# Where the expert tiles of the second layer stand among its attention rows

**Profiler page.** One profiled execution on the slowest core, in us unless ns is written; L12 is line 12 of the kernel. 1 busy time (PEld: TensorE's weight loads), 2 busy tenths in 40 slices (PEclk: granted clock), 3 DMA queues, 4 the chain that ended last, 5 costly groups with the idle time before them and its releaser, 6 DMA issues. The chain is left out here.

```text
span 2306.8 us, 41492 instructions
## 1 busy us (share of the span) xinstructions
PE 1673.7 (73%) x14712; PEld 969.8 (42%) x14712; DVE 1443.0 (63%) x2712; ACT 1051.7 (46%) x2312; POOL 934.1 (40%) x1022
## 2 busy tenths in 40 slices
PE   2737877768898997776777775713689997766883
PEld 2613433435566664433343443411234446654331
DVE  4477776666685676686697784424976653323673
ACT  3314345435555555445545546320345653334653
POOL 2103676661323224444545536430047721114565
PEclk9558888988999999988988977755678989987776
DMA  9712132225555562324424323325012237774333
GB/s 258 221 43 64 53 93 75 88 68 170 160 175 155 156 183 83 104 78 125 125 73 137 108 76 96 99 83 189 22 47 82 74 104 236 230 209 133 97 100 91
DMA packets 259654, 274.57 MB, mean 119 GB/s; under 512 B 29452, under 2 KB 221116, under 8 KB 256284
## 3 DMA queue, kind: packets, MB, share of 16 engines
q1 hardware_dynamic: 194896, 199.22, 29.5%
q0 software_dynamic: 21984, 51.94, 7.6%
q10 hardware_dynamic: 42572, 20.76, 3.2%
HBM read 163.88 MB, written 105.58 MB: 117 GB/s over the span
## 5 line engine op out<-in xcount | busy, mean ns | idle before, releaser
L1110 DVE TENSOR_REDUCE row_max_first<-bank_first 128x1 f32<-128x512 f32 (+3 forms) x704 | 400.7, 631 | 111.2 <-PE bank_first L615 109.1
L826 ACT ACTIVATE probs_first<-bank_first 128x512 f32<-128x512 f32 x640 | 334.8, 608 | 132.8 <-PE bank_first L666 74.4
L610 PE MATMUL bank_first<-k_first,q_first 64*128 64x128 bf16 (+3 forms) x1024 | 147.1, 341 | 153.4 <-DVE row_max_first L1110 83.5
L1981 DVE TENSOR_REDUCE row_max_second<-bank_second 128x1 f32<-128x512 f32 (+3 forms) x352 | 201.9, 633 | 62.0 <-PE bank_second L1705 58.8
L1849 ACT ACTIVATE probs_second<-bank_second 128x512 f32<-128x512 f32 x320 | 170.9, 601 | 87.1 <-PE bank_second L1756 84.4
L1915 POOL DMA_INDIRECT expert_in<-normed_second,slot_id_second x128 | 123.6, 966 | 175.7 <-DVE expert_id_second L2069 134.2
L638 PE MATMUL bank_first<-q_first,k_first 64*128 64x512 bf16 (+3 forms) x1024 | 134.8, 328 | 69.5 <-DMA q_first<-max_first 26.1
L694 PE MATMUL out_first<-probs_first,v_first 128*32 128x512 f32 (+3 forms) x2048 | 180.5, 500 | 4.3 <-ACT probs_first L826 4.2
L1931 POOL DMA_INDIRECT late_second<-expert_out,slot_id_second x128 | 125.9, 984 | 67.4 <-issue 38.1
L968 POOL DMA_INDIRECT expert_in<-normed_first,slot_id_first x128 | 128.5, 1004 | 40.3 <-issue 40.0
L1027 POOL DMA_INDIRECT late_first<-expert_out,slot_id_first x128 | 126.3, 987 | 40.1 <-issue 39.5
(11 more groups left out here) (296 smaller groups left out, 3699.6 us busy)
## 6 DMA issues: line engine op xcount, KB each, us to landing
normed_second<-in_moe_w SPq DMA_DIRECT2D x144, 192.0 KB, 2.8
normed_first<-in_moe_w SPq DMA_DIRECT2D x136, 192.0 KB, 2.8
qk_first<-parts_first SPq DMA_DIRECT2D x32, 384.0 KB
q_first<-qk_first SPq DMA_DIRECT2D x96, 128.0 KB
k_first<-qk_first SPq DMA_DIRECT2D x96, 128.0 KB
expert_in<-zeros_first ACTq DMA_DIRECT2D x16, 640.0 KB, 3.9
normed_second<-expert_in SPq DMA_DIRECT2D x36, 256.0 KB, 3.4
expert_out<-late_second POOLq DMA_DIRECT2D x36, 256.0 KB, 3.7
```

Of the source, the lines that this page charges most:

```text
L610: pe.matmul(dst[half][:, c, 0:(i + 1) * P], q[rows, j0 + c, i * P:(i + 1) * P], k[rows, j0 + c, 0:(i + 1) * P], start=(c == 0), stop=False)
L826: act.activation(probs[:, (5 * g + u) % UNITS, half, :], back[use].tile[:], ACT.Exp).then_inc(back[use].taken, 1)
L1110: dve.tensor_reduce(row_max[:, i, h0:h0 + heads], src[:, :, 0:(i + 1) * P], AX.X, ALU.max)\
L1981: dve.tensor_reduce(row_max[:, i, h0:h0 + heads], src[:, :, 0:(i + 1) * P], AX.X, ALU.max)\
```

**Old kernel.**

| what | value |
|---|---|
| time, median of three runs | 2306.88 us |
| the profiled execution, and its span | 2308.68 us, 2306.8 us |
| start of the first and of the last scatter on GpSimd | 1695.1 us, 1859.3 us |
| SyncE's issues of one row's `stacks` | 1868.5 to 1878.3 us |
| first and last expert number read by SyncE for a quad | 1878.8 us, 2091.9 us |
| exponentials (ACT, L1849) in 1735 to 1880 us | 120, of 20 a row |
| 1730 to 1780 us: PE busy, granted clock, DMA | 49.47 of 50 us, 0.90, 81 GB/s |
| 1930 to 1980 us: PE busy, granted clock, DMA | 39.03 of 50 us, 0.93, 236 GB/s |
| 2130 to 2180 us: PE busy, granted clock, DMA | 43.48 of 50 us, 0.70, 95 GB/s |

**Reference program.**

```python
x = x + s * g                                   # end of the first layer
xn = _layernorm(x, axis=-1)
s = _L1_attn_ref(xn, Wq, Wk, Wv, Wo, scale)     # causal attention of each of the 16 rows
g = _silu(_L1_ffn_ref(xn, router_w, gate_w, up_w, down_w))
x = x + s * g

# inside _L1_ffn_ref
w, idx = lax.top_k(probs, K)                    # K = 2 of 16 experts
xe = x_pad[dispatch]                            # tokens sorted by expert
hidden = silu(einsum(xe, gate_w)) * einsum(xe, up_w)
out = einsum(hidden, down_w) * wbuf
combined = zeros.at[dispatch].add(out)          # back to the tokens
```

**Change tried.**

`EXTRAS2` gives the slots of the expert steps: scatters from the first number on, quads from the second, combining from the third. The quads now stand in slots 7, 8, 9 and 10, nine in each, in place of all 36 in slot 10. The 16 scatter steps stand in slots 2 to 6 in place of 2 to 9; GpSimd has nothing else between them, so the order of its own work stays as it was. Combining still begins in slot 11.

```diff
-EXTRAS2 = (2, 10, 11)
+EXTRAS2 = (2, 7, 11)
```

**After the run.** New time over old: 1.0077, so slower.

| what | before | after |
|---|---|---|
| median of six runs each | 2309.94 us | 2326.22 us |
| lowest to highest | 2303.62 to 2313.86 us | 2317.29 to 2335.53 us |
| span of the profiled execution | 2306.8 us | 2322.5 us |
| first and last scatter start | 1695.1, 1859.3 us | 1691.3, 1855.1 us |
| first and last expert number read by SyncE | 1878.8, 2091.9 us | 1857.8, 2105.8 us |

The ratio of after to before is 1.0077, with a 95% interval of 1.0045 to 1.0108: the kernel became slower by 16 us. What stands behind the quads kept its length (216.7 us beside 214.9), so the time was lost ahead of the last quad.

The account below looks back on a forecast made before the run. TensorE (236 us, some 245 for all quads) and SyncE's issuing (239 us) bound slots 7 to 10: about 255 us against 288, gain 33; a wait of about 53 us ends the quads 22 us later: 2329 us, 2306 to 2356.

Parts of the forecast that it names:

- Slot 7 begins for SyncE at about 1805 us, from 24.2 us a row: Start of slot 7 in SyncE's queue: 1878 - 73 = about 1805 us, with attention rows of 24.2 us each.
- The wait ends between 1850 and 1863 us; with other engines idle a scatter may come nearer to 1.0 us: Head of slot 7: SyncE waits for all scatters, 45 to 58 us, about 53; the last lands about 1863 us or earlier.
- the hope of faster scatters: GpSimd: the last 42 scatters may go nearer to 1.0 us each, not 1.30, and end about 1850 us.
- Everything stops behind that wait: Slot 7: quad 0's first load holds SyncE's queue and the row's own loads; TensorE stops soon after, at the first expert tile.
- Slots 7 to 10 take about 255 us, at least 245; SyncE needs 239 of it, 5.3 a quad and 12 a row: Slots 7 to 10: about 255 us against 288 before; SyncE needs 36 times 5.3 plus about 12 a row, 239 us.
- The step from 239 to 255: Slots 7 to 10: from SyncE's need of 239 us to the forecast length of about 255 us.
- TensorE needs 236 us of the same stretch: Slots 7 to 10: quad work of about 140 us plus four rows of 24 us, 236 us on TensorE.
- the floor of 245 us: Slots 7 to 10 can't be shorter than about 245 us, given TensorE's some 245 and SyncE's 239 us.
- The gain from the mixing is 33 us: Slots 7 to 10: overlapping quads with attention rows takes about 255 us against 288, a gain of 33 us, at most 43.
- The clock after the pause can only be guessed: Granted clock, 0.90 before this stretch and 0.70 after the quads, unknown after the pause; lower, it lengthens slots nearly full on TensorE.

**Why the time went where it did.**

**The main cause.** The kernel became slower by 16 us (2309.94 to 2326.22) because the first load of the quads (groups of four expert tiles) now stands at the head of slot 7, about 50 us before the scatters that it needs are done. SyncE serves its queue in order, so this one wait held the queue from 1805.3 to 1857.3 us, the attention row's own loads with it, and TensorE stood 48.8 us at its first expert tile. That outweighs what the overlap of quads and attention wins. The two halves were measured apart. With half of the scatters left out, so that nothing waited for them, the same placement took 2277.4 us: 33 us less than before, and 49 less than with the standstill (leaving out those scatters alone changed nothing, 2312.1 beside 2310.3). With the quads left in slot 10 and only the wait put at the head of slot 7, the kernel took 2360.3 us, 50 us more. By medians that is 50 - 33 = 17 us, and 16 were measured. By the ratios it is 42 - 33 = 9 us, where 18 were measured (0.77% of 2310); the spread of the run with the wait alone, 31 to 53 us, covers that.

**The forecast was slower by 22 us, 2329 us, and 2326.2 came.** Its steps:

- *Slot 7 begins for SyncE at about 1805 us, from 24.2 us a row:* right. The queue stopped at 1805.3.
- *The wait ends between 1850 and 1863 us; with other engines idle a scatter may come nearer to 1.0 us:* the wait of about 53 us was right (52.0), the hope of faster scatters was not. From the first start to the last the 128 took 163.8 us, beside 164.2 before, although TensorE, VectorE and ScalarE stood still for the last 40 us. The 0.34 us between two scatters isn't waiting for those engines. The landing was put at 4 us after the last start; SyncE went on 2.2 us after it.
- *Everything stops behind that wait:* right. TensorE was busy 1.35 of 50 us. The standstill alone cost 50 us by the medians (42 by the ratio), and no higher clock or slack made it good in the profiled execution.
- *Slots 7 to 10 take about 255 us, at least 245; SyncE needs 239 of it, 5.3 a quad and 12 a row:* 249.5 us from the first load to the end of the last. The quads held the queue 193.0 us (5.4 each), what it serves for the attention rows 42.4 (`stacks`, the loads of queries and keys, 10.8 us each time, and `max_load`, the loads of the row maxima, 2.5), and it stood 14.1 us between these. The row's share was mis-sized: about 13 us with the waits for landed stores in it, not 12, but the last row's `stacks` stand behind the last quad, so four rows come to 42 and not 48. The 14 us of standing had no term. The step from 239 to 255 was given no reason; it covered them.
- *TensorE needs 236 us of the same stretch:* too high. It was busy 209 of 250 us. The stretch held 3.75 rows and not four; and the row's matmuls (86 us of the record by themselves, 23 a row) and the quads' (136 us) overlap by 13 us. SyncE's queue was serving for 235 of 249.5 us, TensorE was busy for 209: the queue was the nearer limit, and of the two reasons for the floor of 245 us only SyncE's holds.
- *The gain from the mixing is 33 us:* 33 us, measured alone. That the two agree so closely is in part luck. In the forecast's own unit, slots 7 to 10, it was 288 - 250 = 38 us, and in the profiled execution without the standstill 6 us went again behind the quads (221.1 beside 214.9 us). Nothing was changed there; the same stretch took 220.6 us in the run with the wait alone.
- *The clock after the pause can only be guessed:* it did not matter. It was 0.55 in the pause, 0.70 in the 10 us after and 1.00 in the next 30, and the 250 us of slots 7 to 10 ran at 0.90, beside 0.92 for the quads before. The Trainium skill, "TensorE: Matmul & The Clock Gate", section "Part 1: The HAM clock gate (the "warmup" mystery)", has the throttled state as the default, which activity releases. The trace agrees: the low level in the pause, the high one soon after work came back.

So the quads end 14 us later than before and not 22: the wait ended 3 us earlier than in the sum (1857 beside 1860), and slots 7 to 10 were 5 to 6 us shorter (249.5 beside 255). Behind the quads 2 us came on top, where nothing was forecast. That 2329 is within 3 us of the measured 2326.2 is luck in part: it was counted from 2306.9 us, and the kernel before has a median of 2309.9 over six runs.

**What a smaller step shows.** With the quads in slots 9 and 10, where SyncE arrives 4 us before the scatters are done, the kernel took 2305.4 us, ratio 0.9979 (0.9958 to 1.0001), where 2298 had been expected. The standstill is nearly gone, but from the first quad load to the last the queue takes 230.4 us, beside 214.7 with all quads in slot 10: 13.7 us more for one more row, 2.6 more for the quads. Against the 24.2 us of a row alone, that leaves 8.5 us of gain, less 3.6 of waiting: about 5.

**What to carry to other kernels.**

Before work is moved earlier, compare the time at which its slot begins with the time at which its input is ready, and ask what else stands in the same in-order queue: here one early wait of 52 us held the loads of attention too, and turned a gain of 33 us into a loss of 16. A gain and a new wait that come with one edit are best measured apart: leave out part of what is waited for, with a control, and put the wait alone into the old kernel. Where a queue's issuing sets the pace, add up all that the queue serves, each item with the waits that it contains, and the time that it stands between them: here 193 us for the quads, 42 for the rows and 14 between.

**What was not expected of the hardware.**

The indirect DMAs of GpSimd kept 1.27 to 1.30 us from start to start whether the other engines were busy or idle: 163.8 us for the 127 steps with 40 us of otherwise idle chip among them, 164.2 without, and 80.1 us for 63 steps (1691.3 to 1771.4) when half were left out.

A nearly full busy share of TensorE (49.5 of 50 us with attention rows alone) was no measure of its speed. The 512-column matmuls of the values took 833 ns in the mean from 1735 to 1880 us before, and 614 ns from 1850 to 2110 us after, though the mean granted clocks of these stretches are close (about 0.87 and 0.90). The means hide two levels. These are two successive bursts of the values in the kernel before, and then two windows inside them (the granted clock is the third number from the end):

```profile
1817.77 2.36 PE L1779 MATMUL out_second<-probs_second,v_second 128*32 128x512 f32 x32
...
1828.11 4.04 PE L1779 MATMUL out_second<-probs_second,v_second 128*32 128x512 f32 x32
```

```profile
1817.80:1820.10 2.30, 2.30 (x34) 0.91 (x33) 0.74 (x1) 1.41 (x3) 1.69 (x3) 1.00 0.22 68
1828.20:1831.20 3.00, 3.00 (x20) 0.83 (x24) 2.18 (x5) 0.00 (x0) 2.12 (x3) 0.50 0.31 96
```

With rows alone every second burst falls, for the most part, into a stretch at 0.50, the 1.2 GHz level, though the engine stands busy all the time: 48 of the 96 matmuls with 512 columns took 1061 ns in the mean, the other 48 took 605. Just ahead of the slow burst shown the engine ran short bf16 matmuls of the scores, just ahead of the fast one f32 projections; whether that is the reason was not tested. Among the quads after the standstill 60 of 64 ran at the full clock, 604 ns, and a burst took 2.36 us in place of 3.6 to 4.0. By an estimate from these durations that is 5 to 6 us over four rows, a part of the 13 us by which TensorE was busy less when quads and rows were mixed.
